# A wait of ScalarE for the output's stores, and ten weight transfers, placed at other routed tiles

## What was changed

The three first late transfers stood ahead of the loop over routed tiles. Now two of them are issued in tile 0 and one in tile 1, after ScalarE's work for that tile. The wait for `rows_out` and `y_out` moves from tile 0 to tile 2. The seven others, which were issued one each in tiles 0 to 6, are issued as two in tile 2 and one each in tiles 3 to 7.

```diff
 FIRST_LATE = [(7, 0), (7, 1), (6, 0)]
 THEN_LATE = [(e, a) for e in (3, 4, 5, 6) for a in range(2) if (e, a) not in FIRST_LATE]
+LATE_AT = {0: FIRST_LATE[0:2], 1: FIRST_LATE[2:], 2: THEN_LATE[0:2]}
+LATE_AT.update({n: [THEN_LATE[n - 1]] for n in range(3, len(THEN_LATE) + 1)})
+LENT_UNTIL = 2
...
                 turn_x(0)
 
-
-
-                for e, a in FIRST_LATE:
-                    load_part(act, place(e), w_at, e, a, late_in)
-
                 def turn_h(n):
...
-                    if n == 0:
+                    if n == LENT_UNTIL:
                         for rows_half in rows_out:
                             act.wait_ge(rows_half, 8 * TOP * T)
                         act.wait_ge(y_out, 16 * TC)
-                    if n < len(THEN_LATE):
-                        e, a = THEN_LATE[n]
+                    for e, a in LATE_AT.get(n, []):
                         load_part(act, place(e), w_at, e, a, late_in)
                 turn_h(SLOT_TILES - 1)
```

## The computation

```python
def _L0_ffn_ref(x, gate_w, base_gate_up, base_down, expert_gate_up, expert_down):
    H, I, E, K = (256, 512, 8, 2)
    base_y = _silu_mul(x @ base_gate_up) @ base_down
    xf = x.reshape(-1, h)                                   # 2048 tokens
    probs = jax.nn.softmax(xf @ gate_w, axis=-1)
    w, idx = jax.lax.top_k(probs, K)
    w = w / w.sum(axis=-1, keepdims=True)
    comb = zeros((n, n_exp)).at[arange(n)[:, None], idx].add(w)
    for e in range(n_exp):
        y = _silu_mul(xf @ expert_gate_up[e]) @ expert_down[e]
        out = out + comb[:, e:e + 1] * y
    return out.reshape(b, s, h) + base_y

x = x + _L0_xattn_ref(_layernorm(x), ctx_2048, ...)
x = x + _L0_ffn_ref(_layernorm(x), ...)
```

## Where the time went without the edit

| | before |
|---|---|
| median of 3 runs | 1262.87 us |
| lowest and highest run | 1259.87 and 1264.06 us |
| span of the profiled execution | 1261.2 us |
| TensorE busy | 1210.1 us, 96% |
| VectorE busy | 800.7 us, 63% |
| ScalarE busy | 689.0 us, 55% |
| GpSimd busy | 361.0 us, 29% |
| bytes moved by DMA | 224.94 MB |

### Profiler output for the unedited kernel

One profiled execution on the slowest core, in us unless ns is written; L12 is line 12 of the kernel. 1 busy time (PEld: TensorE's weight loads), 2 busy tenths in 40 slices (PEclk: granted clock), 3 DMA queues, 4 the chain that ended last, 5 costly groups with the idle time before them and its releaser, 6 DMA issues. The chain is left out here.

```text
span 1261.2 us, 23345 instructions
## 1 busy us (share of the span) xinstructions
PE 1210.1 (96%) x8574; PEld 910.0 (72%) x8574; DVE 800.7 (63%) x1682; ACT 689.0 (55%) x954; POOL 361.0 (29%) x282
## 2 busy tenths in 40 slices
PE   7789999999999999999999999999999997999997
PEld 6667777777777777777777777766556885788885
DVE  4566676777777776767777676777855442444443
ACT  4446666666666666666666666656674222222221
POOL 2103233322332232323232233311202651233332
PEclk8999999999999999999999999999999998999999
DMA  5686566678768666677776666666344939733332
GB/s 146 198 229 182 171 184 172 187 208 217 211 200 236 200 191 205 193 209 217 204 220 188 195 185 172 173 187 154 87 132 174 361 129 352 217 55 51 56 53 37
DMA packets 162284, 224.94 MB, mean 178 GB/s; under 512 B 65583, under 2 KB 132023, under 8 KB 162174
## 3 DMA queue, kind: packets, MB, share of 16 engines
q1 hardware_dynamic: 147998, 191.12, 53.2%
q0 software_dynamic: 9216, 16.46, 6.1%
q10 hardware_dynamic: 4960, 15.86, 3.6%
HBM read 128.40 MB, written 93.58 MB: 176 GB/s over the span
## 5 line engine op out<-in xcount | busy, mean ns | idle before, releaser
L781 DVE TENSOR_REDUCE mx<-side 128x1 f32<-128x400 f32 (+2 forms) x1024 | 535.2, 569 | 145.6 <-PE side L505 133.9
L607 ACT ACTIVATE prob<-st 128x1024 f32<-128x1024 f32 (+1 forms) x416 | 412.9, 1022 | 180.2 <-PE st L526 178.4
L505 PE MATMUL side<-kst,qst 96*128 96x400 f32 (+2 forms) x1024 | 325.8, 377 | 4.0 <-DVE mx L781 2.6
L505 PEld LDWEIGHTS side<-kst,qst 96*128 96x128 f32 x1024 | 186.9, 188 | 114.0 <-issue 42.0
L526 PE MATMUL st<-qst,kst 97*128 97x512 f32 (+1 forms) x832 | 264.7, 400 | 1.1 <-ACT prob L607 0.4
L538 PE MATMUL acc<-prob,v 128*32 128x256 f32 (+1 forms) x3328 | 208.1, 383 | 0.0
L526 PEld LDWEIGHTS st<-qst,kst 97*128 97x128 f32 (+1 forms) x832 | 148.1, 186 | 10.4 <-ACT prob L607 2.3
L814 POOL TENSOR_TENSOR clo<-raw,chi 128x768 fp32r<-128x768 f32 (+1 forms) x32 | 60.8, 1902 | 319.5 <-ACT chi L643 319.5
L538 PEld LDWEIGHTS acc<-prob,v 128*32 128x32 f32 (+1 forms) x3328 | 94.2, 109 | 80.2 <-issue 23.6
L1715 POOL DMA_INDIRECT out<-yg,rows_of x39 | 60.8, 1558 | 163.3 <-DMA out<-yg,rows_of 104.3
L820 POOL TENSOR_TENSOR flo<-fc,fhi 128x768 fp32r<-128x768 f32 (+1 forms) x26 | 49.9, 1918 | 180.1 <-ACT fhi L659 180.1
(11 more groups left out here) (197 smaller groups left out, 1687.5 us busy)
## 6 DMA issues: line engine op xcount, KB each, us to landing
kst<-parts_at SPq DMA_DIRECT2D x90, 400.2 KB, 5.8
parts_at<-parts SPq DMA_DIRECT2D x48, 384.0 KB, 6.6
wall<-w_at ACTq DMA_DIRECT2D x10, 1536.0 KB
w_at<-piece_hi SPq DMA_DIRECT2D x27, 512.0 KB, 6.7
w_at<-piece SPq DMA_DIRECT2D x27, 512.0 KB, 5.9
v<-v_at SPq DMA_DIRECT2D x32, 408.0 KB
raw<-ctx_t SPq DMA_DIRECT2D x24, 384.0 KB, 5.5
piece<-gate_up SPq DMA_DIRECT2D x18, 512.0 KB, 4.7
```

The lines of the kernel that those rows point to most:

```text
L505: pe.matmul(side[u.bank][:, 0:w], t.qst[0:96, pair, col * P:(col + 1) * P], t.kst[0:96, pair, o:o + w], start=True, stop=True).then_inc(si ...
L607: act.activation(prob[0:rows, s, :], st[(KT * g + s) % 2][0:rows, :], ACT.Exp, scale=float(DH) ** -0.5).then_inc(exp_done, 1)
L781: dve.tensor_reduce(mx[:, p % 2, hq, r:r + 1], side[u.bank][:, 0:ranges_of(p)[r][1]], AX.X, ALU.max)\
```

## Timing with the edit

The kernel needs nearly the same time, 0.48% less.

The changed kernel took 1259.03 us (median of 14 runs, 1253.38 to 1267.1); the kernel before, in the same comparison, 1263.76 us (median of 14, 1259.87 to 1267.53). The ratio is 0.9952, 95% interval 0.9936 to 0.9967, which is 6.1 us less (4.2 to 8.1 by the interval).

A forecast was written before the change was run, and what follows sets the result against it. TensorE sets the pace at 5.11 us per routed tile, except around the first wait, where ScalarE waits for the output's stores. Terms: -9.8 + 1.5, about -8.3 us, giving 1254.5 us, range 1251.5 to 1259.5.

The forecast's parts named there:

- The loss of 9.8 us that was to go: Around ScalarE's first wait: second and third gate products start 14.01 and 6.00 us apart against twice 5.11, losing 8.90 + 0.89.
- the second part: TensorE slowed after its idle time, 0.89 us of the loss: six products take 2.44 us that later take 1.56.
- the 8.90 us that the forecast put down to the wait: First to second gate product: 14.01 us against 5.11, while ScalarE waits 9.83 us for the output's last store.
- That these stores would be through by about 1046 and ScalarE's later wait be empty: After the change ScalarE meets the wait near 1051, with only two weight transfers issued before the stores' bytes are through.
- What is given back: Row loads start 9 us earlier, amid 15.7 MB of weight transfers filling the DMA engines some 35 us: 1 to 2 us.
- the way to a slower kernel: Row loads and accumulating stores fall behind in full DMA queues, some eight tiles wait 1 to 2 us each: near 1267 us; slower 0.03.
- That no new wait for the later experts' weights would come: Later experts' weights are first needed after about twelve tiles, over 60 us on; last transfer issued near 1078.

## Looking back

### Why the prediction was right, and what it sized or placed wrongly

The forecast was 1254.5 us, range 1251.5 to 1259.5, faster by over 0.3%. Measured were 1259.03 us against 1263.76, ratio 0.9952 with an interval of 0.9936 to 0.9967: faster, and inside the range near its upper end. The gain is 6.1 us by the ratio where 8.3 were forecast. The time itself lies 4.5 us above the forecast: 2.2 of them are this smaller gain, 0.9 come from the starting point (the forecast set out from 1262.87 us for the kernel before), and the rest is the medians, which differ by 4.7 us and not by 6.1.

**The main cause.** ScalarE, which issues the weight transfers and works in order, no longer stops for the stores of the shared expert's sums to `out`. In the kernel before it waited 9.83 us for them, from about 1042 to 1052, and TensorE's second and third gate products started 14.01 us apart; now they start 5.70 us apart. Counted from TensorE's first product on a routed tile (the turning of its rows) to VectorE's last result, the routed part fell from 216.94 to 206.99 us, 9.95 us less.

**The loss of 9.8 us that was to go: right.** The forecast read it from how far apart the gate products start around the pause. Measured were 9.95 us, and 9.42 us between the two kernels from which four of GpSimd's accumulating stores were left out. The forecast also had a TensorE slowed after its idle time: right too, but it is more than the 0.89 us that stood beside it as the second part. TensorE and the clock in the kernel before (timeline; then a table by stretch, whose third number from the right is the granted clock as a share of full speed):

```profile
1054.08 2.07 PE L2033 MATMUL py<-wall,hgh 128*128 x8 [7.25 <-DVE hgl L1826]
...
1046.00:1051.00 5.00, 0.83 (x5) 0.46 (x3) 0.00 (x0) 0.00 (x0) 0.00 (x0) 1.00 1.04 413
1052.00:1058.00 6.00, 3.92 (x15) 3.72 (x16) 2.16 (x5) 1.36 (x3) 0.00 (x0) 0.50 0.97 351
1059.00:1062.00 3.00, 3.00 (x20) 2.44 (x18) 0.95 (x2) 1.47 (x3) 1.09 (x1) 1.00 1.04 378
```

TensorE stood idle for 7.25 us. From 1052 to 1058 us the granted clock was 0.50, the lower of its two levels (1.2 GHz against 2.4), and it was back at 1.00 from 1059. In that stretch a tile's down product and the next gate product took 2.92 and 2.24 us in the chain of waits; in the kernel after, where the granted clock from 1038 to 1060 us was 1.00, the same two took 1.77 and 1.39. So the pause cost some 7.25 us of idle time and 2.0 of lower clock, and part of the latter lies in the 8.90 us that the forecast put down to the wait. That 9.95 comes so near 9.8 is in part luck. The two distances between gate products fell from 20.01 to 10.90 us together, which is 9.1, as the first of them is still 5.70 and not 5.11; another 0.9 came from row loads that held TensorE less than before, where the forecast had a loss.

**That these stores would be through by about 1046 and ScalarE's later wait be empty: right, with room.** Their bytes were through at 1041.0 us, before the first weight transfer was issued (1041.24), where the forecast had two issued before the stores were through; ScalarE passed the wait near 1051.6 without a pause. The runs show that either half of the change, the later wait or the later first three weight transfers, removes ScalarE's pause. With the transfers moved and the wait left at the first tile the kernel took 1257.13 us (ratio 0.9948), with no pause. With the wait moved and the three transfers left among the stores it took 1258.89 us (0.9963), without a pause either, but the last of them landed 13.0 us after its issue, just as ScalarE came to the wait, and so late that GpSimd's first accumulating store came 16.2 instead of 13.4 us after the first turning, and it ended 8.0 us behind VectorE. So of the two halves the transfers' place is the one to keep: in one trace each, from the first turning to the end of the span, it gave 8.0 us (224.54 to 216.57) and the wait's place alone 4.5 (224.54 to 220.04). The intervals of the two ratios overlap (0.9925 to 0.997, and 0.994 to 0.9987), so the times alone don't rank them.

**What is given back: the step that failed.** The forecast allowed 1 to 2 us for loads of the tiles' rows that land late in full DMA queues. Row loads gave nothing back; they even cost 0.9 us less. In the kernel before two tiles were stretched by them, to 6.02 and 5.48 us from turning to turning against 5.12; after, one tile, to 5.44. What gave back was GpSimd's chain of accumulating stores, which the forecast named only beside the row loads as the way to a slower kernel, and priced there through the tiles, not through the end. Each such store adds a tile's rows to `out` and waits for the one before. Timeline of GpSimd in the kernel after, the first six (the last bracket is its idle time and who ended it):

```profile
1049.56 1.62 POOL L1718 DMA_INDIRECT out<-yg,rows_of  x1 [17.28 <-DVE yg L1843]
...
1057.78 1.58 POOL L1718 DMA_INDIRECT out<-yg,rows_of  x1 [6.60 <-DMA out<-yg,rows_of]
...
1067.43 1.56 POOL L1718 DMA_INDIRECT out<-yg,rows_of  x1 [8.07 <-DMA out<-yg,rows_of]
...
1075.64 1.57 POOL L1718 DMA_INDIRECT out<-yg,rows_of  x1 [6.65 <-DMA out<-yg,rows_of]
...
1084.33 1.56 POOL L1718 DMA_INDIRECT out<-yg,rows_of  x1 [7.12 <-DMA out<-yg,rows_of]
...
1089.90 1.55 POOL L1718 DMA_INDIRECT out<-yg,rows_of  x1 [4.01 <-DVE rows_of L1841]
```

They start 8.2, 9.7, 8.2, 8.7 and 5.6 us apart as long as the weight transfers fill the DMA engines, and VectorE delivers a result every 5.1 to 5.4 us. DMA traffic from 1040 to 1100 us, 40 slices of 1.5 us (busy share in tenths), before and after:

```profile
DMA  9999999996999998998799999999979995400910
DMA  6589999999999999999999999999999810640352
```

The traffic ends at about 1091 us before and 1088 after. In the kernel after it lasts 46 us, from 1042.2 on; the forecast had some 35. The first accumulating store now comes 8.9 us earlier (1058.48 to 1049.56), so the chain has this traffic beside it for 38 us instead of 32. In both traces its pace changes where the traffic ends; that the traffic is what slows it was not tested by a run without it. At the eighth tile GpSimd is 15.5 us behind (1100.11 - 1084.58), in the kernel before 12.3 (1107.27 - 1095.00). From there on the stores go at 4.5 to 4.9 us as a rule against 5.15 for a tile, so GpSimd catches up by about 0.4 us a tile. In the kernel before that was just enough: the last one was issued 1.70 us after VectorE's last result, which is also the least seen in any run here. After, 4.16 us were left, and the tail, from VectorE's last result to the end of the span, grew from 7.60 to 9.99 us. With the first four accumulating stores left out the tail is 7.66 us and the kernel took 1254.61 us, ratio 0.9922. So of 9.95 us the end lost 2.4 us to this chain.

The Trainium skill, page "DMA: Bandwidth & Descriptors", section "Rules for kernel authors", says that an accumulating DMA reads its destination and writes it later, with nothing that holds the bytes between, and that one has to wait for the earlier transfer's semaphore. That is why these stores form a chain at all; no run here overlapped two of them.

**That no new wait for the later experts' weights would come: right.** The last transfer was issued at 1077.6 us, forecast near 1078, and no tile after it stands out.

**The size.** From the first turning to the end, the time in the traces fell by 7.56 us (224.54 to 216.98), 0.60% of the span, inside the interval of the ratio (0.33% to 0.64%). The forecast's 8.3 us lies just above it. The 6.1 us of the ratio and the 7.56 of this pair of profiles agree within that interval.

### What to carry to other kernels

When a wait on the critical engine disappears, look for the next chain that starts at the same event, here the accumulating stores, which also wait for the output's stores, and compare its pace with the pace of the work that feeds it. A queue that works off its backlog at about 4.6 against 5.15 us, with a slower store now and then, needs the whole rest of the kernel for 16 us of it, so what it loses early shows at the very end. And before moving a wait, ask what makes its transfer late: keeping 4.6 MB of weights out of the way of 1 MB of stores brought the last of them home in 2.8 us instead of 12.4, and the wait's own place no longer mattered.

### What was not expected of the hardware

- In the kernel after, the indirect accumulating store of 128 rows of 1 KB needed 8.2 to 9.7 us from start to start beside the weight transfers and 4.5 to 4.9 us as a rule without, though it moves little; its landing time was 3.8 us in the median and 8.9 us at most.
- The same instructions ahead of the changed part began the routed tiles at times from 1036.12 to 1041.35 us in the six profiled executions. In the first 100 us the mean granted clock of TensorE was 0.95 in the kernel before, 0.93 in the one that began first, and 0.90 in the two that began latest; from 100 to 900 us it was 1.00 in all six. VectorE's first step of the routing came at 963.7 us in the kernel before and at 967.5 in the latest, so most of the spread was there by then. It comes to 5 us that have nothing to do with a change at 1037 us, twice what the backlog cost; that the clock is the cause was not tested.
